# The second feed-forward's down projection: one float32 product per block in place of two products of float32r halves

## The chip, the cores and the metric

The kernel runs on the eight cores of one Trainium2 chip. Each core has its own engines: PE (TensorE: matmuls; PEld is its weight load, which overlaps), DVE (VectorE), ACT (ScalarE), POOL (GpSimd) and SP (SyncE, which issues DMAs here). The cores exchange nothing. The metric is the device time of the slowest core, in microseconds (us).

## The reference

Two layers of attention and a ternary-weight feed-forward, each followed by a residual addition and a layer norm, on a float32 input of 4 x 512 x 256. Only the last feed-forward is touched by the change:

```
def _L1_ffn_ref(x, w_gate_up, w_proj):            # H = 1024, D = 256
    ...
    gu = jnp.einsum('bsd,hd->bsh', x, wq_gu)      # wq_*: ternary per group of 64, times its scale
    gate, up = jnp.split(gu, 2, axis=-1)
    h = jax.nn.silu(gate) * up
    hn = rms_norm(h)
    wq_p = ternary_quant(w_proj)
    return jnp.einsum('bsh,dh->bsd', hn, wq_p)
...
x = _layernorm(x + _L0_attn_ref(...))
x = _layernorm(x + _L0_ffn_ref(...))
x = _layernorm(x + _L1_attn_ref(...))
x = _layernorm(x + _L1_ffn_ref(...))
```

## The kernel before

Two cores share a batch row of 512 tokens. In layer 0 both work on all 512 tokens; from the second attention's queries on each has two tiles of 128 tokens of its own (`OWN` = 2, `OT` = 256 tokens). Each engine has its own instruction list, written out by hand; counting semaphores order them. There is no planner: what is written first on an engine is run first.

The feed-forward is written once, as the class `Ffn`, and used twice: `f0` (layer 0, eight steps of which four belong to each half of the tokens) and `f1` (layer 1, `f.rms` true, four steps). A step t works on two of the eight blocks of 128 hidden channels and 256 tokens:

- PE, `up_gate`: 16 matmuls of 256 columns, the float16 high half and then the low half of x against the ternary weights `wug`, into two PSUM banks (up in columns 0 to 255, gate in 256 to 511). In `f1` three pairs of banks take turns (`f.ring` = 3).
- ACT: sigmoid of up into `fsig` (line 647). DVE: `ft` = up x sigmoid (663), then `fhf` = gate x `ft` (669), the hidden values in float32, in two buffers.
- For the down projection the hidden values are split: ACT writes `fhh`, the value rounded to float32r (634), and POOL `fhl` = `fhf` - `fhh` (569; of the last step DVE writes it). In `f1` ACT also writes the squares (640) and DVE adds them up over the steps (686).
- PE, `down`: for each of two token tiles and two channel blocks, one matmul with `fhh` and one with `fhl` as stationary operand against the same 256 columns of `wdn`; both accumulate in the tile's own bank. It waits for `f.hl`.

PE's order in `f1` is up_gate 0, 1, 2, 3, then down 0, 1, 2, then `square_sums` (the squares against two columns of ones, a first half of sums over the earlier steps and a second half of the last step), then down 3. ACT and POOL turn the sums into 1/rms (`frms`), and `added` (DVE, 694) waits for `frms` and for down 3, multiplies and adds into `yo`. Behind it stand the last layer norm (476 to 504) and the output's DMA.

A matmul whose operands are both F32R shows in the trace as one record; one on plain F32 operands shows as two records, each with its own weight load. PE's records have line 906 wherever the helper `mm` issues them, so they are told apart by their tiles. F32R and F32 tiles are both written "f32" by the trace on PE.

Of the kernel before, what the change touches and what calls it, by code (L numbers as in the profile page):

```python
# [16 lines left out]
F32 = mybir.dt.float32  # L17
# [3 lines left out]
ACT = mybir.ActivationFunctionType  # L21
ALU = mybir.AluOpType
# [3 lines left out]
P = 128  # L26
# [4 lines left out]
OT = OWN * P  # L31
# [5 lines left out]
NE = DE // P  # L37
# [161 lines left out]
def r(ap):  # L199

    return ap.bitcast(F32)

def build(nc, ins, out):
    ctx = ExitStack()
    with ctx:

        base = (nc.sbuf_base + 63) // 64 * 64
        where = {"common": base}

        def sb(region, name, shape, dt):
            size = 2 if dt in (F16, BF16) else 4
            n = size
            for x in shape[1:]:
                n *= x
            at = where[region]
            where[region] = at + (n + 31) // 32 * 32
            return nc.alloc_sbuf_tensor_at(name, list(shape), dt, offset=at)
# [25 lines left out]
        wdn = sb("common", "wdn", [P, NE, D], F32R)  # L244
# [75 lines left out]
        fsig = sb("ff", "fsig", [P, 2, S], F32)  # L320
        ft = sb("ff", "ft", [P, 2, S], F32)
        fhf = sb("ff", "fhf", [P, 2, S], F32)
        fhh = sb("ff", "fhh", [P, NE, S], F32R)
        fhl = sb("ff", "fhl", [P, NE, S], F32R)
        fsq = sb("ff", "fsq", [P, 2, S], F32)
        frms = sb("ff", "frms", [P, OWN], F32)
        where["a1"] = where["ff"]
        where["a1ff"] = top
        raw1 = sb("a1", "raw1", [P, NC, 1024], F32)
        wo1 = sb("a1", "wo1", [P, 2, 4, D], F32)  # L330
# [152 lines left out]
        def rstd_of(pool, f, w, hf):  # L483
            k = 2 * w + hf
            pool.wait_ge(f.stats[w], 3 * hf + 3)
            nc.gpsimd.tensor_tensor(rvar[:, k], bnmv[:, k, :, 1], epsc[:, 0:1].broadcast_to([P, 2]), ALU.add).then_inc(f.rstep[w], 1)
            nc.gpsimd.tensor_tensor(nmean[:, k], bnmv[:, k, :, 0], minus[:], ALU.mult)
            pool.wait_ge(f.rstep[w], 2 * hf + 1)
            nc.gpsimd.tensor_tensor(rstd[:, k], rvar[:, k], mhalf[:, 0:2], ALU.pow).then_inc(f.rstep[w], 1)  # L489
            pool.wait_ge(f.rstep[w], 2 * hf + 2)  # L490
            nc.gpsimd.tensor_tensor(nmean[:, k], nmean[:, k], rstd[:, k], ALU.mult).then_inc(f.rs[w], 1)

        def normalize(eng, f, w, hf):

            k = 2 * w + hf
            t = f.y[:, f.halves[hf], :][:, 0]
            eng.wait_ge(f.rs[w], hf + 1)
            nc.scalar.activation(t, t, ACT.Identity, scale=rstd[:, k, 0:1], bias=nmean[:, k, 0:1]).then_inc(f.norm[w], 1)
# [47 lines left out]
        def step_bank(f, t):  # L546

            return (2, 0, 6)[t % f.ring]

        def up_of(f, t):  # L550
            return ps[:, step_bank(f, t):step_bank(f, t) + 2, 0:OT]

        def gate_of(f, t):
            return ps[:, step_bank(f, t):step_bank(f, t) + 2, OT:2 * OT]

        def wide(b):
            return b.rearrange("p (e n) -> p e n", e=PER)

        def hidden(b, t):

            hf, k = divmod(t, HALF_STEPS)
            return b[:, PER * k:PER * (k + 1), bass.ts(hf, OT)]

        def squares_of(f, t):

            return fsq[:, min(t, 1)] if t < f.steps - 1 else ft[:, t % 2]

        def hidden_low(op, f, t):
            op.tensor_tensor(hidden(fhl, t), wide(fhf[:, t % 2]), r(hidden(fhh, t)), ALU.subtract).then_inc(f.hl, 1)  # L569

        def down_bank(hf):
            return 4 + 2 * hf

        def ffn_pool(pool, f, hook=nothing):
            for t in range(f.steps - 1):
                pool.wait_ge(f.hh, t + 1)
                hidden_low(nc.gpsimd, f, t)
                hook(t)
            if f.rms:
                pool.wait_ge(f.msq, 1)  # L580
                nc.gpsimd.tensor_tensor(frms[:], frms[:], mhalf[:, 0:OWN], ALU.pow).then_inc(f.msq, 1)
            rstd_of(pool, f, POST, len(f.halves) - 1)
# [16 lines left out]
        def down(pe, mm, f, t):  # L599

            hf, k = divmod(t, HALF_STEPS)
            pe.wait_ge(f.hl, t + 1)
            for i in range(2):
                o, tok = ps[:, down_bank(hf) + i, 0:D], bass.ts(2 * hf + i, P)
                for e in range(PER * k, PER * (k + 1)):
                    mm(o, fhh[:, e, tok], wdn[:, e], e == 0, False)
                    last = mm(o, fhl[:, e, tok], wdn[:, e], False, e == NE - 1)
            last.then_inc(f.down, 1)
# [22 lines left out]
        def ffn_act(act, f, hook=nothing):  # L631
            def high(t):
                act.wait_ge(f.h, t + 1)
                nc.scalar.activation(hidden(fhh, t), wide(fhf[:, t % 2]), ACT.Copy).then_inc(f.hh, 1)  # L634

            def squared(t):
                act.wait_ge(f.h, t + 1)
                if 2 <= t < f.steps - 1:
                    act.wait_ge(f.sqadd, t - 1)
                nc.scalar.activation(squares_of(f, t), fhf[:, t % 2], ACT.Square).then_inc(f.sq, 1)  # L640

            for t in range(f.steps + 1):
                if t < f.steps:
                    act.wait_ge(f.ug, t + 1)
                    if t >= 2:
                        act.wait_ge(f.t, t - 1)
                    nc.scalar.activation(wide(fsig[:, t % 2]), up_of(f, t), ACT.Sigmoid,
                                         scale=1.0 if f.rms else ffscale[:, 0:1]).then_inc(f.sig, 1)
                if t:
                    high(t - 1)  # L650
                    if f.rms:
                        squared(t - 1)
                hook(t)
            if f.rms:
                act.wait_ge(f.ssmm, 1)
                nc.scalar.activation(frms[:], ps[:, 0, 0:2 * OWN].rearrange("p (i n) -> p i n", n=2)[:, :, 0],
                                     ACT.Identity, scale=1.0 / DE, bias=epsc[:, 1:2]).then_inc(f.msq, 1)
            normalize(act, f, POST, len(f.halves) - 1)

        def ffn_dve(dve, f, hook=nothing):  # L660
            for t in range(f.steps):
                dve.wait_ge(f.sig, t + 1)
                nc.vector.tensor_tensor(wide(ft[:, t % 2]), up_of(f, t), wide(fsig[:, t % 2]), ALU.mult).then_inc(f.t, 1)
                dve.wait_ge(f.t, t + 1)
                if t >= 2:
                    dve.wait_ge(f.hl, t - 1)
                    if f.rms:
                        dve.wait_ge(f.sq, t - 1)
                nc.vector.tensor_tensor(wide(fhf[:, t % 2]), gate_of(f, t), wide(ft[:, t % 2]), ALU.mult).then_inc(f.h, 1)
                if f.rms and t >= 2:  # L670
                    squares_added(dve, f, t - 1)
                hook(t)
            dve.wait_ge(f.hh, f.steps)
            dve.wait_ge(f.hl, f.steps - 1)
            hidden_low(nc.vector, f, f.steps - 1)
            hook(f.steps)
            if f.rms:
                dve.wait_ge(f.msq, 2)
            added(dve, f, len(f.halves) - 1)

        def squares_added(dve, f, t):

            dve.wait_ge(f.sq, t + 1)
            if t >= 2:
                dve.wait_ge(f.sqadd, t - 1)
            nc.vector.tensor_tensor(fsq[:, 0], fsq[:, 0], fsq[:, 1], ALU.add).then_inc(f.sqadd, 1)

        def added(dve, f, hf):

            t = f.y[:, f.halves[hf], :]  # L690
            dve.wait_ge(f.down, HALF_STEPS * (hf + 1))
            if f.rms:
                for i in range(OWN):
                    last = nc.vector.scalar_tensor_tensor(t[:, i], ps[:, down_bank(hf) + i, 0:D], frms[:, i:i + 1], t[:, i], ALU.mult, ALU.add)
            else:
                last = nc.vector.scalar_tensor_tensor(t, ps[:, down_bank(hf):down_bank(hf) + 2, 0:D], ffscale[:, 7:8], t, ALU.mult, ALU.add)
            last.then_inc(f.add, 1)
            dve.wait_ge(f.add, hf + 1)
            stats(dve, f, POST, hf)
# [95 lines left out]
        def _(pool):  # L795
# [60 lines left out]
            def beside_ffn0(t):  # L856
                if t == HALF_STEPS + 1:
                    rstd_of(pool, f0, POST, 0)
                if t in (3, 6):
                    columns_low1(0, t - 3)  # L860

            ffn_pool(pool, f0, beside_ffn0)

            def rms1(m):
# [24 lines left out]
            for n in SLOTS_1:  # L889
# [8 lines left out]
                if piece_at1(n) is not None and piece_at1(n) not in VECTOR_PIECES1:  # L898
                    ffn_kept1(pool, nc.gpsimd, piece_at1(n))
            rstd_of(pool, f1, PRE, 0)  # L900
            ffn_pool(pool, f1)

        @block.tensor
# [369 lines left out]
        def _(act):  # L1273
# [133 lines left out]
            def beside_ffn0(t):  # L1407
# [8 lines left out]
                if t == 2 * HALF_STEPS:  # L1416
# [3 lines left out]
                    ffn_magnitudes1(0)  # L1420

            ffn_act(act, f0, beside_ffn0)
            act.wait_ge(s_sub, 1)

# [550 lines left out]
```

## Time and profile before

| what | value |
|---|---|
| median of 3 runs | 358.42 us (358.3 to 361.96) |
| the profiled execution | 362.02 us |
| its slowest core's span (core 0) | 360.2 us |
| spans of the other cores | 352.8 to 356.8 us |
| mean granted TensorE clock, core 0 | 0.927 |
| busy on core 0: PE, DVE, ACT, POOL | 302.4, 227.4, 195.1, 191.1 us |

### The profile page before, as it was taken

To read this page: it belongs to the slowest core of one execution; us is meant where nothing else is said; L and a number is where in the kernel's file an instruction comes from. 1 tells how busy PE (TensorE), PEld (TensorE's weight loads), DVE (VectorE), ACT (ScalarE), POOL (GpSimd) and SP (SyncE) were. 2 spreads that over 40 slices of the span, in tenths; PEclk is the share of its full clock that TensorE was granted. 3 is DMA by queue.
4 is the path that set the end of the run, shared out by engine and by line. 5 is a ranking of instruction groups with operands and counts; after the bars stand their busy time and mean duration, and the time that the engine had idled before them with its cause. 6 is when DMAs were issued, how large, how long until landed. Compare 5 with 4: busy or idle time off the path is not lost.

```text
span 360.2 us, 5853 instructions; the slowest of 8 cores (352.8 to 360.2 us)
## 1 busy us (share of the span) xinstructions
PE 302.4 (84%) x2078; PEld 250.2 (69%) x2078; DVE 227.4 (63%) x384; ACT 195.1 (54%) x474; POOL 191.1 (53%) x194
## 2 busy tenths in 40 slices
PE   0889438899999999999789785688999999886792
PEld 0767335678787787787678774567888888765582
DVE  2267485247797868434376878768869767674272
ACT  3234252983746565544445646365786648863360
POOL 0200780569194675994145518555877647783142
PEclk9967885999999999999899899799999999999695
DMA  6541896610101010003532320201100101000000
GB/s 203 183 153 29 234 288 224 203 34 2 31 0 32 0 32 0 2 2 115 238 110 67 100 77 0 89 29 59 61 0 2 58 2 59 0 2 2 0 2 29
DMA packets 13757, 24.78 MB, mean 69 GB/s; under 512 B 1952, under 2 KB 8992, under 8 KB 13600
## 3 DMA queue, kind: packets, MB, share of 16 engines
q1 hardware_dynamic: 13728, 24.40, 21.1%
q8 instruction: 17, 0.28, 0.4%
q14 instruction: 12, 0.10, 0.1%
HBM read 22.04 MB, written 0.26 MB: 62 GB/s over the span
## 4 chain that ended last, share of the span: by engine, by line
PE 43%; DVE 8%; POOL 4%; ACT 3%; issue 2%; POOLq 0%; DVEq 0%; ACTq 0%
PE ps L906 38%; PE ps L1011 1%; PE ps L1178 1%; PE ps L514 1%; PE ps L1200 1%; DVE ql L1815 1%; POOL fhl L569 1%; DVE yo L1828 1%; DVE bnst L476 1%; POOL rstd L489 1%; DVE fs L1835 1%; DVE w1l L1720 1%; DVE p L1797 0%; POOL wug L716 0%; DVE fm L710 0%
## 5 line engine op out<-in xcount | busy, mean ns | idle before, releaser
L1610 DVE TENSOR_REDUCE negm<-ps 128x2 f32<-128x1024 f32 (+3 forms) x32 | 26.3, 822 | 31.5 <-PE ps L906 31.4
L1317 ACT ACTIVATE E<-ps,negm 128x512 f32<-128x512 f32 (+3 forms) x64 | 33.2, 531 | 7.7 <-DVE negm L1610 7.3
L906 PE MATMUL ps<-kTh,qh 128*128 128x256 f32 (+2 forms) x64 | 25.0, 390 | 13.4 <-DVE ql L1663 12.1
L831 POOL TENSOR_TENSOR ql<-qf,qh 128x1024 fp32r<-128x1024 f32 x6 | 14.3, 2385 | 38.0 <-ACT qh L1336 38.0
L821 POOL TENSOR_TENSOR swp<-swp,sinq 64x1024 f32<-64x1024 f32 x7 | 16.6, 2366 | 22.2 <-DMA swp<-qf 21.8
L906 PEld LDWEIGHTS ps<-kTh,qh 128*128 128x128 f32 x64 | 12.5, 195 | 19.5 <-issue 18.1
L906 PE MATMUL ps<-pT,c 128*64 128x128 f32 x320 | 24.0, 280 | 0.9 <-DVE oT L1631 0.9
L710 POOL TENSOR_TENSOR fm<-fm,fs 128x512 bf16<-128x512 bf16 x10 | 11.6, 1160 | 23.6 <-DVE fm L1837 23.6
L1011 PE MATMUL ps<-ident,E 128*128 128x128 f32 x160 | 23.8, 281 | 0.0
L906 PE MATMUL ps<-v,pT 128*128 128x256 f32 x96 | 23.4, 379 | 0.0
L906 PEld LDWEIGHTS ps<-pT,c 128*64 128x64 f32 x320 | 17.3, 136 | 7.2 <-issue 7.2
L569 POOL TENSOR_TENSOR fhl<-fhf,fhh 128x512 fp32r<-128x512 f32 x10 | 12.7, 1275 | 17.4 <-ACT fhh L634 17.4
L906 PE MATMUL ps<-kTl,qh 128*128 128x256 f32 (+2 forms) x64 | 21.6, 338 | 0.0
L906 PE MATMUL ps<-kTh,ql 128*128 128x256 f32 (+2 forms) x64 | 21.6, 337 | 0.0
L1345 ACT ACTIVATE pT<-ps 128x512 f32<-128x512 f32 (+1 forms) x16 | 8.8, 548 | 22.0 <-PE ps L1011 22.0
L1433 ACT ACTIVATE E<-ps,negm 128x256 f32<-128x256 f32 (+1 forms) x32 | 18.5, 594 | 1.4 <-DVE negm L1782 1.3
L1326 ACT ACTIVATE qf<-ps 128x512 f32<-128x512 f32 x16 | 9.6, 599 | 17.3 <-PE ps L906 17.3
L1011 PEld LDWEIGHTS ps<-ident,E 128*128 128x128 f32 x160 | 18.5, 145 | 0.4 <-issue 0.3
L906 PEld LDWEIGHTS ps<-v,pT 128*128 128x128 f32 x96 | 17.1, 190 | 1.7
L822 POOL TENSOR_TENSOR qf<-qf,cosq 64x1024 f32<-64x1024 f32 x7 | 17.9, 2561 | 0.0
L825 POOL TENSOR_TENSOR qf<-qf,swp 64x1024 f32<-64x1024 f32 x7 | 17.3, 2472 | 0.5
L1782 DVE TENSOR_REDUCE negm<-ps 128x2 f32<-128x512 f32 (+1 forms) x16 | 15.3, 954 | 3.4 <-PE ps L906 3.1
(250 smaller groups left out, 1002.9 us busy)
## 6 DMA issues: line engine op xcount, KB each, us to landing
raw<-in_w1qkv SPq DMA_DIRECT2D x16, 256.0 KB, 2.8
wraw<-in_ffn SPq DMA_DIRECT2D x3, 1024.0 KB, 9.7
wraw<-in_ffn SPq DMA_DIRECT2D x1, 3072.0 KB, 12.1
rawqn<-in_w0qn SPq DMA_DIRECT2D x4, 512.0 KB, 3.5
rawo<-in_w0o SPq DMA_DIRECT2D x4, 512.0 KB, 5.7
swp<-qf SPq DMA_DIRECT2D x16, 128.0 KB, 2.4
wo<-in_w1o SPq DMA_DIRECT2D x4, 512.0 KB, 4.0
rawpe<-in_w0pe SPq DMA_DIRECT2D x4, 256.0 KB, 4.8
```

The lines of the kernel that those rows point to most:

```text
L569: op.tensor_tensor(hidden(fhl, t), wide(fhf[:, t % 2]), r(hidden(fhh, t)), ALU.subtract).then_inc(f.hl, 1)
L710: op.tensor_tensor(fm_, fm_, fs_, ALU.mult).then_inc(s_fwp, 1)
L821: nc.gpsimd.tensor_tensor(w_, w_, sinq[64:128, :].unsqueeze(1).broadcast_to([64, 2, S]), ALU.mult).then_inc(s_rope_mul, 1)
L822: nc.gpsimd.tensor_tensor(q_[64:128], q_[64:128], cosq[64:128, :].unsqueeze(1).broadcast_to([64, 2, S]), ALU.mult).then_inc(s_rope_mul, 1)
L825: nc.gpsimd.tensor_tensor(q_[64:128], q_[64:128], w_, ALU.add).then_inc(s_rope_out, 1)
L831: nc.gpsimd.tensor_tensor(ql0[:, at[0], at[1]], q_, r(qh0[:, at[0], at[1]]), ALU.subtract).then_inc(a0.projlo, 1)
L906: return nc.tensor.matmul(o, l, rr, start=start, stop=stop)
L1011: last = nc.tensor.transpose(o[:, bass.ts(k, P)], E0[:, n % 2, j, bass.ts(k, P)], ident[:])
L1317: last = nc.scalar.activation(E0[:, n % 2, j, 0:kw(i)], o[:, 0:kw(i)], ACT.Exp, bias=negm[:, n % 4, j:j + 1], accum_out=lsum[:, n % 8, j:j ...
L1433: last = nc.scalar.activation(E1[slot][:, j], o[:, 0:WIDTH1[slot]], ACT.Exp, bias=negm[:, n % 4, j:j + 1], accum_out=lsum[:, n % 8, j:j + 1])
L1610: nc.vector.tensor_reduce(negm[:, n % 4, :], o[:, :, 0:kw(unit0(n)[1])], axis=AX.X, op=ALU.max, negate=True).then_inc(a0.negmax, 1)
L1782: nc.vector.tensor_reduce(negm[:, n % 4, :], o[:, :, 0:WIDTH1[slot]], axis=AX.X, op=ALU.max, negate=True).then_inc(a1.negmax, 1)
```

## The change

In `f1` alone the hidden values go from DVE straight into a new float32 tile `fh1`, which holds all eight channel blocks and lies where `fhh` lies (a tile that `f1` no longer uses). `fhh`, `fhl` and `fhf` aren't written in `f1`: ACT's copy, POOL's subtraction (three steps) and DVE's (the last step) are left out, and the waits for them too. `down` issues one matmul on plain float32 operands (`fh1` and `wdn` read as float32) where it issued two on float32r operands, and waits for `f.h`, DVE's product, instead of `f.hl`. ACT squares from `fh1`. DVE's product no longer waits for a buffer, as every step has its own place in `fh1`. `f0` is unchanged.

```diff
+        hidden_at = where["ff"]
         fhh = sb("ff", "fhh", [P, NE, S], F32R)
...
+        where["h1"] = hidden_at
+        fh1 = sb("h1", "fh1", [P, NE, OT], F32)
...
+        def hidden_of(f, t):
+
+            return hidden(fh1, t) if f.rms else wide(fhf[:, t % 2])
...
             for t in range(f.steps - 1):
-                pool.wait_ge(f.hh, t + 1)
-                hidden_low(nc.gpsimd, f, t)
+                if not f.rms:
+                    pool.wait_ge(f.hh, t + 1)
+                    hidden_low(nc.gpsimd, f, t)
                 hook(t)
...
-            pe.wait_ge(f.hl, t + 1)
+            pe.wait_ge(f.h if f.rms else f.hl, t + 1)
             for i in range(2):
                 o, tok = ps[:, down_bank(hf) + i, 0:D], bass.ts(2 * hf + i, P)
                 for e in range(PER * k, PER * (k + 1)):
+                    if f.rms:
+                        last = mm(o, fh1[:, e, tok], r(wdn[:, e]), e == 0, e == NE - 1)
+                        continue
                     mm(o, fhh[:, e, tok], wdn[:, e], e == 0, False)
                     last = mm(o, fhl[:, e, tok], wdn[:, e], False, e == NE - 1)
...
-                nc.scalar.activation(squares_of(f, t), fhf[:, t % 2], ACT.Square).then_inc(f.sq, 1)
+                nc.scalar.activation(wide(squares_of(f, t)), hidden_of(f, t), ACT.Square).then_inc(f.sq, 1)
...
                 if t:
-                    high(t - 1)
                     if f.rms:
                         squared(t - 1)
+                    else:
+                        high(t - 1)
...
-                if t >= 2:
+                if t >= 2 and not f.rms:
                     dve.wait_ge(f.hl, t - 1)
-                    if f.rms:
-                        dve.wait_ge(f.sq, t - 1)
-                nc.vector.tensor_tensor(wide(fhf[:, t % 2]), gate_of(f, t), wide(ft[:, t % 2]), ALU.mult).then_inc(f.h, 1)
+                nc.vector.tensor_tensor(hidden_of(f, t), gate_of(f, t), wide(ft[:, t % 2]), ALU.mult).then_inc(f.h, 1)
...
-            dve.wait_ge(f.hh, f.steps)
-            dve.wait_ge(f.hl, f.steps - 1)
-            hidden_low(nc.vector, f, f.steps - 1)
+            if not f.rms:
+                dve.wait_ge(f.hh, f.steps)
+                dve.wait_ge(f.hl, f.steps - 1)
+                hidden_low(nc.vector, f, f.steps - 1)
```

## Rows read from the trace of the kernel before

**Rows 1.** Chain that ended last, 336 to 354 us: start, duration, what.

```profile
336.99 9.36 PE ps L906 x64
...
346.96 0.53 ACT fhh L634
...
347.56 1.29 POOL fhl L569
...
348.90 4.71 PE ps L906 x32
...
353.71 0.88 DVE yo L694 x2
```

**Rows 2.** Timeline of PE, 346 to 354 us: start, duration, engine, operation, wait before.

```profile
346.09 0.36 PE L906 MATMUL ps<-wdn,fhh 128*128 128x256 f32 x1
...
348.09 0.28 PE L906 MATMUL ps<-wdn,fhl 128*128 128x256 f32 x1
...
348.90 0.39 PE L906 MATMUL ps<-wdn,fhh 128*128 128x256 f32 x1 [0.53 <-POOL fhl L569]
...
349.95 0.95 PE L906 MATMUL ps<-ones,fsq 128*128 128x2 f32 x8
...
350.75 1.03 PE L906 MATMUL ps<-ones,ft 128*128 128x2 f32 x8
...
351.65 0.46 PE L906 MATMUL ps<-wdn,fhh 128*128 128x256 f32 x1
...
352.97 0.41 PE L906 MATMUL ps<-wdn,fhh 128*128 128x256 f32 x1
...
353.19 0.41 PE L906 MATMUL ps<-wdn,fhl 128*128 128x256 f32 x1
```

**Rows 3.** Timeline of plain float32 matmuls in the second attention, 325 to 328 us.

```profile
325.76 1.89 PE L906 MATMUL ps<-wo,oT 128*128 128x256 f32 x8
```

**Rows 4.** Tile wo, 300 to 361 us: count, then minimum, median, maximum ns.

```profile
L906 PE MATMUL ps<-wo,oT x40: 379/379/483, 301.3 to 330.6; 128*128 128x256 f32 x40
```

**Rows 5.** Timeline of DVE, ACT and POOL beside the down projection.

```profile
346.58 1.07 DVE L686 TENSOR_TENSOR fsq<-fsq 128x512 f32<-128x512 f32 x1
...
347.57 0.68 DVE L663 TENSOR_TENSOR ft<-ps,fsig 128x512 f32<-128x512 f32 x1
...
348.29 0.69 DVE L669 TENSOR_TENSOR fhf<-ps,ft 128x512 f32<-128x512 f32 x1
...
348.90 0.68 DVE L686 TENSOR_TENSOR fsq<-fsq 128x512 f32<-128x512 f32 x1
...
349.55 0.62 ACT L640 ACTIVATE ft<-fhf 128x512 f32<-128x512 f32 x1
...
352.16 0.69 POOL L581 TENSOR_TENSOR frms<-frms,mhalf 128x2 f32<-128x2 f32 x1 [3.32 <-ACT frms L656]
```

**Rows 6.** Stretches of core 0: busy us of each engine, granted clock, DMA.

```profile
core 0: us, PE busy (x) PEld busy (x) DVE busy (x) ACT busy (x) POOL busy (x), PEclk, DMA share, GB/s
...
211.50:214.50 3.00, 1.31 (x8) 0.84 (x8) 2.67 (x7) 1.31 (x3) 0.04 (x1) 1.00 0.00 0
...
250.00:300.00 50.00, 50.00 (x309) 43.81 (x309) 38.62 (x71) 35.67 (x98) 34.97 (x49) 1.00 0.07 23
...
348.30:351.60 3.30, 2.77 (x25) 2.70 (x24) 1.97 (x3) 1.23 (x3) 0.55 (x1) 1.00 0.00 0
351.70:353.60 1.90, 1.90 (x9) 1.60 (x8) 0.00 (x0) 0.26 (x1) 0.69 (x1) 0.52 0.00 0
```

**Rows 7.** A stretch of core 5, columns as in rows 6.

```profile
344.90:346.10 1.20, 1.19 (x6) 0.89 (x5) 0.00 (x0) 0.00 (x0) 0.69 (x1) 0.50 0.00 0
```

**Rows 8.** Timeline of PE, 23 to 44 us, at the lower clock.

```profile
23.75 2.77 PE L906 MATMUL ps<-rawk,rawqn 128*128 128x64 f32 x12
...
42.29 0.63 PE L906 MATMUL ps<-kTl,qh 128*128 128x512 f32 x1
42.71 0.63 PE L906 MATMUL ps<-kTh,ql 128*128 128x512 f32 x1
```

## The prediction, made before the changed kernel ran

> **What bounds the kernel now.** I read the chain of waits first, over the last 30 us only, as the change touches nothing before the second feed-forward. From 336.99 to 346.34 the chain is PE without a gap: the 64 records of up and gate. Then it leaves PE: ACT's rounding of step 2, POOL's subtraction of step 2 (1.29 us), back to PE at 348.90 for 32 records, and over to DVE's addition at 353.71 [rows 1]. So the reader is to see two things: PE is the bound of this stage, and the splitting of step 2 opens one hole in it.
>
> The timeline of PE gives the hole and the rates [rows 2]. The first two down steps are 16 records from 346.09, the last one starting at 348.09. The next record starts at 348.90; at the pace of the others it would have started at 348.21, so the hole is 0.69 us, of which the row calls 0.53 idle. Down 2 runs from 348.90, the sums of squares begin at 349.95, their second half at 350.75, down 3 at 351.65, and its last record is at 353.19, 0.41 long: PE is done at 353.60.
>
> The pace matters more. In down 0 and 1 the mean step is (348.09 - 346.09) / 15 = 0.133 us, gaps at the joints included, and 8 records of down 2 and its hand-over take 349.95 - 348.90 = 1.05, 0.131 each. In down 3 it is 353.19 - 352.97 = 0.22 us [rows 2]: the granted clock has gone from 1.00 to 0.50 at about 351.6 [rows 6]. Core 5 is at 0.50 in the same place [rows 7], and the other six cores show the same step of 0.21 to 0.22 us between their last records. What PE did in the 3.3 us ahead of that fall was thin: the hole, eight 256-column records, and 16 records of only two columns each, although the busy time reads 2.77 of 3.30 [rows 6].
>
> **The change part by part.**
>
> *The matmuls (added and removed).* Two float32r records per block become one plain float32 matmul, which is two records. The count stays at 32 records in the stage (4 steps x 4 blocks x 2); what changes is the length of one. The nearest row is the output projection of the second attention: plain float32, the same 128x128 stationary tile, the same 256 columns, the clock at 1.00, four matmuls in 8 records in 1.89 us [rows 3]; the last record's end is modelled at 0.379 us from its start [rows 4]. The step is (1.89 - 0.38) / 7 = 0.216 us, against 0.131. So a block costs 0.43 us instead of 0.26. The weight loads are as many as before and hide under the longer streams.
>
> TensorE's page in the Trainium skill ("TensorE: Matmul & The Clock Gate", section on the back-to-back issue gap) gives about 131 ns per matmul for a sustained stream of 512-column matmuls with their weight loads. If a float32 record of two passes over 256 columns went at that rate, the change would cost PE nothing; the row with 0.216 speaks against it, and I take the row.
>
> *The wait (removed).* Down 2 now waits for DVE's product of step 2, which was there when ACT's rounding of it began at 346.96 [rows 1], before down 0 had run far. The hole of 0.69 goes. Down 0 and 1 have their products by then as well.
>
> *Sum on PE, clock at 1.00 throughout.* Down 0 to 2: 24 x 0.216 = 5.18, from 346.09 to 351.27. Sums of squares: 351.65 - 349.95 = 1.70 as before, to 352.97. Down 3: 7 x 0.216 + 0.38 = 1.89, to 354.86. Before it was 353.60 [rows 2]. The difference is +1.26 us: down 0 to 2 took 349.95 - 346.09 - 0.69 = 3.17 of work and now takes 5.18, +2.01; the hole gives back 0.69; and down 3 is about as long as before (1.89 against 1.95), since before it ran at half the clock.
>
> *Joints between down steps*, a semaphore wait ahead of the first record: before, the step into down 1 takes about 0.03 more than the others; between the two groups of plain float32 ahead of rows 3 there was nothing to see. Bounds 0 to 0.05 each, three of them; I take 0, so +0.15 at most.
>
> *ACT, POOL, DVE (removed work).* ACT loses four copies (0.53 us of one on the chain), POOL three subtractions of 1.29 [rows 1], DVE a fourth. PE is ahead of none of them now, so their worth is nothing unless PE comes to wait: with the split gone, DVE's adding of squares, which takes 1.07 beside POOL's subtraction and 0.68 in the next step [rows 5], takes 0.68 in both. The last product, which ended at 348.98, then ends near 348.6; its squares, 0.62 long, near 349.3, where before they ended at 350.17 [rows 5]. PE wants them at 351.27. That is 2 us of cover; if it were gone, PE would wait, which is what bounds the cheap rival below.
>
> *Behind PE.* `frms` ended at 352.85 [rows 5], 1.2 us behind the sums; it moves with them to 354.15, still ahead of PE's new end at 354.86. DVE's addition, the norm and the DMA keep their lengths and move by 1.26. Nothing is moved past a queue: SP's list is the same, POOL's and ACT's are shorter. `fh1` lies inside a region that was written in this stage before, so no tile or address of another stage moves: 0.
>
> So the profiled execution goes from 362.02 to 363.28, and since the stage is the same on every core, the median from 358.42 to 359.7 (+0.35%). The profiled run stands 3.6 us above the median with one core 3.4 us behind the next; the edit doesn't bear on that.
>
> **The rivals.**
>
> *A. The clock falls ahead of down 3 here as well.* Before, it fell 5.5 us behind the start of down 0 (351.6 - 346.09), and the thin stretch of sums is still there. At 0.50 a float32r record of 512 columns takes 42.71 - 42.29 = 0.42 us [rows 8]; as many columns pass in a plain float32 record of two passes. Down 3 is then 7 x 0.42 + 0.63 = 3.6 instead of 1.89, the sum +1.26 + 1.7 = +3.0, the median 361.4. For it: all eight cores fell at this place. Against it: the hole is gone and the down work ahead of the sums is 65% denser; only 1.7 us are thin, and from 211.5 to 214.5 PE was busy 1.31 of 3.00 us and the clock stayed at 1.00 [rows 6].
>
> *B. Slower by more than 1%: the clock falls 5.5 us behind the start of down 0, as before.* That is now inside the sums (351.6, with 5.18 us of down in front), so some 13 of their 16 records run at half clock too. Short records at that clock take (2.77 - 0.35) / 11 = 0.22 us [rows 8], against 1.70 / 16 = 0.106 now: 13 x 0.11 = 1.4 us more. Sum +3.0 + 1.4 = +4.4, 362.8 (+1.2%). It passes 1% (3.6 us) if the fall catches at least six records of the sums. Against it: what lies ahead of 351.6 would be dense float32 and no longer thin.
>
> *C. The float32 record is as cheap as a float32r record* (or the operands are run in a reduced form, so that the change doesn't cost what plain float32 costs): 24 x 0.12 = 2.9, to 349.0; the second half of the sums waits for the squares at 349.3 and ends near 351.0; down 3, at the higher clock, ends near 352.0. That is 1.6 us less, 356.8 (-0.45%). Against it: [rows 3], same shapes.
>
> *D. A load limit holds the clock between its two levels* while all cores stream float32. Halfway, at 0.75, the stage's 32 x 0.216 = 6.9 us become 9.2, 2.3 more than the forecast: 362.0. Against it: in the 50 us from 250 on PE is busy 50.00 us, with much plain float32 in it, and the clock reads 1.00 [rows 6]. The same page of the Trainium skill, in its part on the clock gate, tells of such a limit at 13/16 of the full clock once three cores of a die run dense matmuls; by it the stage would be 1.6 us longer than the forecast. The row just named disagrees with it.
>
> **How the numbers follow.** Chances: forecast 0.79, A 0.09, B 0.04, C 0.05, D 0.03. A measurement of this kernel tells about 1% from no change (its own three runs are 1% apart). Only B is clearly beyond it, and A comes near it (0.84%); with the spread of the runs, which reaches 3.6 us above the median, I give slower by over 1% a chance of 0.10, faster by over 1% 0.02 and within 1% 0.88. The range takes in the forecast less the usual 0.4% between runs (358.3), the joints, A, D and nearly B: 358.3 to 362.6. C is left out.
>
> **What would show it.** Right: in the changed kernel's timeline 24 records `wdn,fh1` follow up and gate without a gap, 0.216 us apart, the sums start 5.2 us behind the first, down 3 is again 0.216 us apart at clock 1.00 and PE waits for nobody; no copy `fhh` or `fhl` in the last 25 us; PE's end 8.8 us behind the first down record instead of 7.5. Wrong: records 0.13 or 0.43 apart, the clock at 0.50 in down 3 or in the sums, or PE waiting for DVE's product or the squares. My forecast hangs on the clock above all: its level in down 3 is worth 1.7 us, more than the change itself.

## The result, and the profile after

The changed kernel takes 360.49 us (median of 22 runs) against 358.58 us of the kernel before (22 runs, same chip): ratio 1.0056, 95% interval 1.0033 to 1.0079. That is 2.0 us more (1.2 to 2.8). Three of these executions stand far above the rest (372.78 and 385.29 of before, 397.15 of the changed kernel, the last with a granted clock of 0.79 to 0.80 on the four cores of one die) and are left out of the ratio, as such runs are everywhere below. The forecast was 359.7 from 358.42, +1.3 us, with 358.3 to 362.6 as range. The profiled execution took 358.72 us, its slowest core 356.9; the cores lie between 354.9 and 356.9 us.

The slowest of eight cores is a noisy measure: which core is late changes from run to run. Below, the mean of all cores' spans over the runs is given beside the ratio.

The chain of the changed kernel on its slowest core (2), start, duration, what; it answers to [rows 1]:

```profile
332.96 17.33 PE ps L917 x112
350.30 0.03 issue
350.33 0.02 DVEq L702
350.35 0.04 issue
350.39 0.88 DVE yo L705 x2
```

PE no longer hands the chain to ACT and POOL and takes it back: from the first up and gate matmul to the last down matmul it is one piece of 17.33 us. The timeline of the same core, which answers to [rows 2] and [rows 5]:

```profile
341.43 5.35 PE L917 MATMUL ps<-wdn,fh 128*128 128x256 f32 x24
...
341.84 0.68 DVE L697 TENSOR_TENSOR fsq<-fsq 128x512 f32<-128x512 f32 x1
...
343.16 0.69 DVE L679 TENSOR_TENSOR fh<-ps,ft 128x512 f32<-128x512 f32 x1
343.76 0.68 DVE L697 TENSOR_TENSOR fsq<-fsq 128x512 f32<-128x512 f32 x1
343.88 0.63 ACT L651 ACTIVATE ft<-fh 128x512 f32<-128x512 f32 x1 [0.64 <-DVE fh L679]
...
346.61 0.95 PE L917 MATMUL ps<-ones,fsq 128*128 128x2 f32 x8
...
347.42 1.03 PE L917 MATMUL ps<-ones,ft 128*128 128x2 f32 x8
...
348.31 1.97 PE L917 MATMUL ps<-wdn,fh 128*128 128x256 f32 x8
...
348.83 0.70 POOL L589 TENSOR_TENSOR frms<-frms,mhalf 128x2 f32<-128x2 f32 x1 [17.98 <-ACT frms L668]
```

The 24 records of down 0 to 2 take 346.61 - 341.43 = 5.18 us, 0.216 each, and no wait stands among them. The sums take 1.70 as before, down 3 takes 1.97, and PE ends at 350.28, 8.85 us behind its first down record. The clock, by stretches of this core (PE busy, PEld, DVE, ACT, POOL, then the granted clock):

```profile
341.40:346.60 5.20, 5.20 (x26) 4.59 (x25) 3.01 (x5) 1.86 (x3) 0.00 (x0) 1.00 0.00 0
346.60:348.30 1.70, 1.70 (x17) 1.69 (x16) 0.00 (x0) 0.00 (x0) 0.00 (x0) 1.00 0.00 0
348.30:350.30 2.00, 1.98 (x10) 1.43 (x9) 0.00 (x0) 0.26 (x1) 0.70 (x1) 1.00 0.00 0
```

It stays at 1.00 through down 3, where it had fallen to 0.50 before [rows 6]. I measured the same distance, first down record to PE's end, on every core of each kernel: 7.25 to 7.56 us before (mean 7.44), 8.85 or 8.86 on all eight cores after. So the stage itself is 1.42 us longer: +1.31 by the start of the sums (5.18 us behind the first record against 3.87), nothing in the sums, and +0.1 in down 3. All experiments are read by this distance, and by DVE's start behind the first down record where something other than PE's end sets it.

### The profile page after: what moved, and what is told of

The parts are those of the page before. It is cut to its first block, busy times and chain, and to the rows that moved or that the text cites. A ratio compares the mean times of both kernels' runs of the same rounds, so it can differ in the third digit from the quotient of the medians.

```text
span 356.9 us, 5842 instructions; the slowest of 8 cores (354.9 to 356.9 us)
## 1 busy us (share of the span) xinstructions
PE 303.2 (85%) x2078; PEld 250.5 (70%) x2078; DVE 225.3 (63%) x383; ACT 193.6 (54%) x470; POOL 186.9 (52%) x191
## 4 chain that ended last, share of the span: by engine, by line
PE 44%; DVE 9%; POOL 3%; ACT 3%; issue 2%; POOLq 0%; DVEq 0%; ACTq 0%
PE ps L917 39%; PE ps L1022 1%; PE ps L1189 1%; PE ps L517 1%; PE ps L1211 1%; DVE ql L1826 1%; DVE yo L1839 1%; DVE bnst L479 1%; POOL rstd L492 1%; DVE fs L1846 1%; DVE w1l L1731 1%; DVE p L1808 0%; POOL wug L727 0%; DVE fm L721 0%; DVE fm L1848 0%
## 5 line engine op out<-in xcount | busy, mean ns | idle before, releaser
L917 PE MATMUL ps<-kTh,qh 128*128 128x256 f32 (+2 forms) x64 | 25.0, 390 | 11.8 <-DVE ql L1674 10.5
L1467 ACT ACTIVATE pT<-ps 128x256 f32<-128x256 f32 (+1 forms) x16 | 8.0, 499 | 16.6 <-PE ps L1189 16.6
```

The lines of the kernel that those rows point to most:

```text
L917: return nc.tensor.matmul(o, l, rr, start=start, stop=stop)
```

## The experiments

Seven kernels, each measured beside the kernel before. "Distance" is that from the first down record to PE's end; "cores" is the change of the mean span of all cores over the runs, against the kernel before in the same job (354.93 us in the first four, 355.05 in the last three).

| kernel | distance, us | DVE's start, mean, us | clock in down 3 | cores, us | ratio, 95% interval |
|---|---|---|---|---|---|
| before | 7.25 to 7.56 | 7.55 | falls on 8 cores | | |
| changed, again | 8.85 to 8.86 | 8.97 | 1.00 on 8 | +1.53 | 1.0050, 1.0010 to 1.0090 |
| split kept | 8.85 to 8.86 | 8.97 | 1.00 on 8 | +1.92 | 1.0064, 1.0025 to 1.0102 |
| no hole | 6.94 to 7.25 | 7.21 | falls on 8 | -0.43 | 0.9997, 0.9954 to 1.0039 |
| step 2 plain | 6.74 to 6.77 | 6.85 | 1.00 on 8 | -0.58 | 0.9989, 0.9943 to 1.0035 |
| step 3 plain | 9.15 to 9.23; 7.53 to 7.54 | 8.68 | 0.50 on 5; 1.00 on 3 | +1.26 | 1.0035, 1.0002 to 1.0068 |
| high half only | 5.68 to 5.69 | 6.21 | falls at or behind PE's end | -1.69 | 0.9964, 0.9929 to 0.9999 |
| dense sums | 6.75 to 6.78 | 6.92 | 1.00 on 8 | -0.61 | 0.9997, 0.9967 to 1.0026 |

From DVE's start to the end of the span the mean over the cores is 6.5 to 6.6 us in every kernel, so what moves in this stage moves DVE's start.

**The changed kernel again.**

> The changed kernel once more, unchanged, beside the others on the same chip. The forecast's sum says +1.3 us over the kernel before; the first comparison gave +2.0 us (1.2 to 2.8). If the difference is that of the stage alone, the median core moves by 1.3 to 1.5 us; if something else is later in the changed kernel, the median core moves by 1.8 or more.

The median core moves by 1.4 us (356.20 from 354.80) and the mean core by 1.53; the expectation asked for 1.8 or more if something else were late too. The ratio is 1.0050. So the cost is that of the stage. The intervals of both comparisons hold it.

**The split's work put back, the matmuls left plain.**

```diff
-            pe.wait_ge(f.h if f.rms else f.hl, t + 1)
+            pe.wait_ge(f.hl, t + 1)
...
-                    if f.rms:
-                        squared(t - 1)
-                    else:
-                        high(t - 1)
+                    high(t - 1)
+                    if f.rms:
+                        squared(t - 1)
```

and POOL's and DVE's subtractions with their waits as before, reading `fh1`, which lies over a dead tile of the attention here.

> The changed kernel with the split's work put back (ACT's copies, POOL's and DVE's subtractions, and down waiting for the low half), while the matmuls stay plain float32 from fh1; the halves are computed and not used. Theory of the prediction (PE's longer records are all of the cost, and the split's work is hidden under them): the low half of step 2 is there 2.8 us behind the first down record, two plain float32 down steps last 3.5 us, so PE waits for nothing; PE's end stands 8.8 to 8.9 us behind its first down record as in the changed kernel, and the time is that of the changed kernel within 0.3 us, 1.3 us above the kernel before. Rival (the removed wait and work gave something back in the changed kernel): a hole ahead of down 2 or of the sums, PE's end 9.2 to 9.6 behind, the time 0.4 to 0.7 us above the changed kernel.

Its slowest core (1), timeline:

```profile
344.71 5.35 PE L916 MATMUL ps<-wdn,fh 128*128 128x256 f32 x24
...
345.13 1.05 DVE L696 TENSOR_TENSOR fsq<-fsq 128x512 f32<-128x512 f32 x1
...
346.10 1.27 POOL L576 TENSOR_TENSOR fhl<-fh,fhh 128x512 fp32r<-128x512 f32 x1 [0.47 <-ACT fhh L644]
...
351.59 1.97 PE L916 MATMUL ps<-wdn,fh 128*128 128x256 f32 x8
```

Down 2 waits for a low half that ends at 347.37, 2.66 us behind the first record; its own turn comes at 344.71 + 16 x 0.216 = 348.17. The distance is that of the changed kernel to 0.01 us. So leaving the split's work out bought nothing in the changed kernel: the plain matmuls alone are the cost. The mean of its cores is 0.4 us above that of the changed kernel, the lower edge of what the rival asked for; but no hole opened and distance and DVE's start are equal, so I take the 0.4 us as the error of such a mean (nine runs here, twelve there).

**Short records without the hole.**

```diff
-            pe.wait_ge(f.hl, t + 1)
+            if f.rms and t == 2:
+                pe.wait_ge(f.hh, 3)
+            else:
+                pe.wait_ge(f.hl, min(t + 1, 3) if f.rms else t + 1)
...
-                    last = mm(o, fhl[:, e, tok], wdn[:, e], False, e == NE - 1)
+                    last = mm(o, (fhh if f.rms and t == 2 else fhl)[:, e, tok], wdn[:, e], False, e == NE - 1)
```

> The kernel before, with the low half of step 2 left out: POOL doesn't compute it, and down 2 multiplies the high half twice, so PE has as many float32r records as before and waits for ACT's rounding only. Theory of the prediction (the hole is worth its 0.69 us): PE's end 6.8 us behind the first down record instead of 7.4 to 7.5. Rival 1 (the hole is partly covered): the sums wait for DVE's last addition of squares, about 3.5 us behind the first down record, and their second half for ACT's last squares at 4.1; PE gains 0.3 to 0.4 us only, the end at 7.1. Rival 2 (the hole is what lets the clock fall): the granted clock stays at 1.00 through down 3, which then lasts 1.1 instead of 1.95 us, and the end is 0.8 us earlier still.

PE on its slowest core (3):

```profile
344.53 1.10 PE L910 MATMUL ps<-wdn,fhh 128*128 128x256 f32 x8
345.96 1.05 PE L910 MATMUL ps<-ones,fsq 128*128 128x2 f32 x8 [0.33 <-DVE fsq L690]
346.88 1.03 PE L910 MATMUL ps<-ones,ft 128*128 128x2 f32 x8
347.77 0.36 PE L910 MATMUL ps<-wdn,fhh 128*128 128x256 f32 x1
347.97 0.28 PE L910 MATMUL ps<-wdn,fhl 128*128 128x256 f32 x1
...
348.74 0.41 PE L910 MATMUL ps<-wdn,fhh 128*128 128x256 f32 x1
348.95 0.41 PE L910 MATMUL ps<-wdn,fhl 128*128 128x256 f32 x1
```

As the high half of step 2 counts twice, this kernel computes another result; it is for timing alone. Down 2 follows at once, and then PE waits for DVE's addition of squares: the hole has moved. The mean distance is 7.10, a gain of 0.34 us where the row had shown a hole of 0.69. Rival 1 holds. The last records are 0.21 apart, so the clock falls in down 3 without the hole ahead of down 2, and rival 2 didn't happen. It isn't ruled out by this run alone, as half of the idle time is still there, as a wait of 0.33 ahead of the sums.

**Step 2 alone in plain float32.**

```diff
+                    if f.rms and t == 2:
+                        last = mm(o, wide(fhf[:, 0])[:, e - PER * k, tok], r(wdn[:, e]), e == 0, e == NE - 1)
+                        continue
                     mm(o, fhh[:, e, tok], wdn[:, e], e == 0, False)
```

> The kernel before, with step 2 alone in plain float32, straight from DVE's product; steps 0, 1 and 3 keep the two float32r halves. Down 2 then has 8 records 0.216 apart where the hole and 8 short records stood: 16 short records 2.1 us, down 2 1.7, sums 1.7, so down 3 starts 5.55 us behind the first down record as before. If the dense work in place of the hole keeps the clock at 1.00 (theory: what decides is how thin the stretch ahead is), down 3 lasts 1.1 us, PE ends at 6.65, and the norm factor, 1.2 us behind the sums, is ready at 6.75 and sets DVE's start: 0.7 us faster than before. If the clock falls all the same (rival: the sums of two columns alone do it), PE ends at 7.4 to 7.5 and the time is that of before within 0.2 us.

ACT's copy and POOL's subtraction of step 2 are left out with it. Its slowest core (6):

```profile
342.37 0.36 PE L914 MATMUL ps<-wdn,fhh 128*128 128x256 f32 x1
...
344.50 1.89 PE L914 MATMUL ps<-wdn,fhf 128*128 128x256 f32 x8
346.23 0.95 PE L914 MATMUL ps<-ones,fsq 128*128 128x2 f32 x8
347.04 1.03 PE L914 MATMUL ps<-ones,ft 128*128 128x2 f32 x8
347.93 0.36 PE L914 MATMUL ps<-wdn,fhh 128*128 128x256 f32 x1
...
348.72 0.28 PE L914 MATMUL ps<-wdn,fhh 128*128 128x256 f32 x1
348.84 0.28 PE L914 MATMUL ps<-wdn,fhl 128*128 128x256 f32 x1
...
349.22 0.88 DVE L702 SCALAR_TENSOR_TENSOR yo<-ps,frms,yo 128x256 f32<-128x256 f32 x2 [2.56 <-POOL frms L582]
```

Down 3 starts 5.56 us behind the first record, just where it did before, but its records are 0.12 apart instead of 0.21: the clock stays at 1.00 on all eight cores. DVE's addition then starts at 349.22 and waits for the norm factor from POOL, no longer for PE. So the plain records in the place of the hole cost nothing, and the gain is the clock's. The kernel keeps both halves of the precision, and its cores are 0.6 us faster, which the ratio can't tell from no change.

**Step 3 alone in plain float32.**

```diff
+                    if f.rms and t == 3:
+                        last = mm(o, wide(fhf[:, 1])[:, e - PER * k, tok], r(wdn[:, e]), e == 0, e == NE - 1)
+                        continue
                     mm(o, fhh[:, e, tok], wdn[:, e], e == 0, False)
```

> The kernel before, with step 3 alone in plain float32 (down 3, behind the sums of squares); steps 0 to 2 keep their two halves, so everything ahead of down 3 is as before, the hole too. If the clock falls 5.6 to 6.0 us behind the first down record as in the kernel before, down 3 runs 8 plain records at half clock, 0.42 to 0.43 apart: 3.5 us instead of 1.95, PE's end 8.9 to 9.1 us behind the first down record instead of 7.44, the cores 1.5 us slower. That is as much as the whole change costs with four plain steps, since there the clock stays. If plain records cost less at half clock, or the clock stays, PE's end is at 7.4.

ACT's copy and DVE's subtraction of step 3 are left out with it. Its slowest core (6), where the clock fell:

```profile
350.01 3.66 PE L914 MATMUL ps<-wdn,fhf 128*128 128x256 f32 x8
```

its stretch (the clock is the first figure behind POOL):

```profile
350.20:353.40 3.20, 3.20 (x8) 2.21 (x7) 0.00 (x0) 0.25 (x1) 0.69 (x1) 0.50 0.00 0
```

and core 0, where it didn't:

```profile
344.72 1.97 PE L914 MATMUL ps<-wdn,fhf 128*128 128x256 f32 x8
```

The same eight records take 3.66 us at half clock and 1.97 at full clock: 1.69 us, the 1.7 of rival A. Five cores lost it and three didn't. One plain step behind the fall is dearer (9.2) than four plain steps that keep the clock (8.86). On the three that kept it, the clock had risen at another moment against the stage: 4.1 us ahead of the first down record on two of them and 5.3 on the third, against 4.5 to 4.7 on the five. That the moment decides is what these eight cores suggest; no run changed it by itself. It doesn't explain the other kernels: the rise was 4.2 to 4.6 us ahead on the eight cores of the kernel before, which all lost the clock, and 4.4 to 4.7 on the eight of "step 2 plain", which all kept it. In the changed kernel it was 4.3 to 4.7 on seven cores and 5.4 on the core shown.

**The high half only.**

```diff
-        fh1 = sb("h1", "fh1", [P, NE, OT], F32)
+        fh1 = sb("h1", "fh1", [P, NE, OT], F32R)
...
-                        last = mm(o, fh1[:, e, tok], r(wdn[:, e]), e == 0, e == NE - 1)
+                        last = mm(o, fh1[:, e, tok], wdn[:, e], e == 0, e == NE - 1)
```

> The changed kernel with the tile fh1 in float32r: DVE rounds the product as it writes it, and down has one float32r matmul per block, 16 records in all in place of 32. It leaves out the low halves, so the hidden values keep float32r's precision only. Theory (with short records PE isn't the bound of the stage): down 0 and 1 last 1.0 us, down 2 0.5; the sums wait for DVE's addition of squares, which is there 3.1 to 3.5 us behind the first down record, and end at about 4.9; down 3 ends at 5.6, and the norm factor, 1.2 us behind the sums, sets DVE's start at about 6.2, 1.3 us ahead of the kernel before and 2.7 ahead of the changed one. Rival (PE stays the bound): PE's end at 4.0.

ACT takes the squares of the rounded values too.

Its slowest core (7):

```profile
342.48 1.67 PE L917 MATMUL ps<-wdn,fh 128*128 128x256 f32 x12
...
345.64 1.05 PE L917 MATMUL ps<-ones,fsq 128*128 128x2 f32 x8 [1.49 <-DVE fsq L697]
...
347.45 0.72 PE L917 MATMUL ps<-wdn,fh 128*128 128x256 f32 x4
...
347.96 0.69 POOL L589 TENSOR_TENSOR frms<-frms,mhalf 128x2 f32<-128x2 f32 x1 [17.33 <-ACT frms L668]
348.69 0.88 DVE L705 SCALAR_TENSOR_TENSOR yo<-ps,frms,yo 128x256 f32<-128x256 f32 x2 [3.10 <-POOL frms L589]
```

PE is no longer the bound: it waits 1.49 us for the squares, and DVE waits for the norm factor. DVE starts 6.21 us behind the first record, as expected (before: 353.71 - 346.09 = 7.62). This kernel takes 0.9964 of the time before, with an interval that ends just below 1, and its cores are 1.7 us faster. It pays with the precision of float32r in the hidden values.

**Dense sums.**

```diff
-                        last = mm(ps[:, 0, 2 * i:2 * i + 2], wide(squares_of(f, b * (f.steps - 1)))[:, e, bass.ts(i, P)], ones[:, 0:2], first, end)
+                        last = mm(ps[:, 0, bass.ts(i, P)], wide(squares_of(f, b * (f.steps - 1)))[:, e, bass.ts(i, P)], ones[:], first, end)
```

> The kernel before, with the sums of squares taken against all 128 columns of ones in place of two: the same 16 records, which at the higher clock should still start 0.10 to 0.11 us apart, as their weight loads set the pace. Nothing else is changed, the hole and the two halves stay. If what counts for the clock is how many columns PE streams (theory), it stays at 1.00, down 3 lasts 1.1 instead of 1.95 us, PE's end is at 6.6 instead of 7.44 behind the first down record, the norm factor sets DVE's start at 6.8, and the cores are 0.7 us faster. Rival: only the sort of the matmul or the hole counts and the clock falls as before: PE's end at 7.4, or later if the wider sums take longer.

Its slowest core (0):

```profile
348.81 1.05 PE L906 MATMUL ps<-ones,fsq 128*128 128x128 f32 x8
...
349.70 1.06 PE L906 MATMUL ps<-ones,ft 128*128 128x128 f32 x8
...
350.51 0.36 PE L906 MATMUL ps<-wdn,fhh 128*128 128x256 f32 x1
...
351.31 0.28 PE L906 MATMUL ps<-wdn,fhh 128*128 128x256 f32 x1
...
351.42 0.28 PE L906 MATMUL ps<-wdn,fhl 128*128 128x256 f32 x1
```

and the stretch that answers to the one of 3.30 us in [rows 6], as far behind the first down record:

```profile
347.16:350.46 3.30, 2.75 (x24) 2.69 (x24) 1.97 (x3) 1.24 (x3) 0.55 (x1) 1.00 0.00 0
```

The sums take 350.51 - 348.81 = 1.70 us with 128 columns as with two, and the clock holds on all eight cores, with the split and POOL's wait in place. On two of them the clock had risen 4.1 and 5.3 us ahead of the first down record, where "step 3 plain" kept it with thin sums too; the other six, at 4.4 to 4.7, are the evidence. So the hole isn't enough for the fall, and wider sums alone prevent it. The thin sums aren't enough either: "step 2 plain" has them and keeps the clock. Before, both come together; a fuller step 2 or wider sums each suffice to keep the clock, and moving half of the idle time away ("no hole") doesn't. The gain is down 3's half clock, cut short by the norm factor.

## Why the prediction was right, and where its sizes were off

**The record's length** (0.216 us, read from the output projection [rows 3, 4]) was exact: 5.18 us for 24 records, forecast 5.18. The Trainium skill's rate of 131 ns for a sustained stream of 512-column matmuls ("TensorE: Matmul & The Clock Gate", section on the back-to-back issue gap) isn't what these traces show: single float32r records of 512 columns in the kernel before start 0.23 us apart at clock 1.00 (from 293.29 to 294.45 us), and the plain records of 256 columns 0.216. The formula that the same section of the Trainium skill gives for a matmul by itself, N / 2.4 + 2.5 ns, makes an estimate of 218 ns if a plain record is read as two passes over its 256 columns, and the 216 ns agree with it.

**Down 3** took 1.97, forecast 1.89: the first record behind the sums costs 0.08 more, as the float32 group behind a wait in the attention did (1.99 at 329.02 against 1.89). That is the joint into down 3, for which the forecast took 0 and allowed 0.05; the joints into down 1 and 2 cost nothing. (Before, the joint into down 1 had cost 0.13: 0.03 ahead of its first record, which the forecast counted, and 0.10 behind it.) It's the only term of PE's sum that was off; PE's end was forecast 8.77 us behind its first record and came at 8.85.

**The base** was core 0's distance, 7.51; the eight cores' mean is 7.44. The forecast had the fall 5.5 us behind the first down record; the granted clock changes 5.7 us behind it on core 0 and between 5.65 and 6.0 on the eight, and the later it falls the shorter the distance (7.56 on the first, 7.25 on the last). With the mean as base and the longer down 3, +1.42 instead of +1.26. The interval of the measured +2.0 (1.2 to 2.8) holds either. The cores' mean in the repeat, +1.53, leaves 0.1 us that no row places.

**The hole.** The sum on PE treated it as 0.69 us given back. As a sum over PE that holds, but it isn't what the wait was worth: with the short records its removal gains 0.34, as the next wait stands behind it, and with the plain ones its return costs nothing. The forecast named the squares as next in line, yet set their limit only in rival C.

**The squares' cover** was right: the last squares were there at 344.51, 3.1 us behind the first record (forecast 3.2), and PE wanted them at 347.42, for the second half of the sums. So the cover was 2.9 us; the forecast's 2 us went by the first half, which doesn't read them. The addition of squares fell from 1.07 to 0.68 us with POOL's subtraction gone, as forecast, and was 1.05 again with it back.

**The clock** stayed, as the forecast with its chance of 0.79 had it. The reason given, a denser stretch ahead of down 3, is borne out on the kernel before: "step 2 plain" and "dense sums" both stream more in the same time and keep the clock, and "no hole" doesn't. In the changed kernel itself nothing was taken away again to see the clock fall. Rival A was priced right (1.69 us where the clock was at half) and didn't happen; with it, by estimate (8.85 + 1.69), all eight cores would have stood near 10.5. Rival B didn't happen on any core. Rival C didn't happen either (0.216 a record, not 0.12). Its price was a little off: it had PE's end at 352.0, 5.9 us behind the first down record, and left `frms` out, while in "high half only", which runs at float32r's pace with one product, the norm factor sets DVE's start at 6.21. That two products at that pace would end there too is an estimate; no run has them. Rival D: no clock between 0.50 and 1.00 held in the stage.

## What to carry to other kernels

One plain float32 matmul is not cheaper than the two float32r products it replaces: per block of 256 columns it is 0.43 us against 0.24. In the step whose halves arrive late it cost nothing here, as it filled a wait. Before counting a wait as a gain, take the next waiting instruction behind it on the same engine. Where a stream of dense matmuls is broken by a short thin one, look at the clock in what follows: a change that costs PE time can give part of it back there.

## What the runs showed of the hardware

- With sixteen matmuls of two columns each ahead of down 3 PE was busy 2.77 of 3.30 us [rows 6], and yet the clock fell to 1.2 GHz on all eight cores; with 128 columns in each of them, in the same 1.70 us, it stayed at 2.4 GHz on all eight, and PE was busy 2.75 of 3.30 us. The profile's busy time doesn't tell the two apart. The Trainium skill ("TensorE: Matmul & The Clock Gate", section on the clock gate) has the clock follow how busy PE has been lately; read as the profile's busy time, these two kernels don't bear it out.
- The same program kept the clock on three cores and lost it on five ("step 3 plain"), for 1.6 to 1.7 us between cores. The cores that kept it differ in when the clock last rose; that this is the cause isn't shown by a run of its own. One core's trace isn't enough to price such a stage.
- A DVE addition of 128x512 in float32 took 0.68 us alone and 1.05 to 1.08 us when it started beside a POOL subtraction of the same size. In three kernels (before, "split kept", "step 2 plain") it ended 0.55 us behind the end of that subtraction, so how much longer it takes depends on how much of the subtraction is left. DVE's product of the same size, which reads PSUM, kept its 0.69 us beside the same subtraction (345.98 in the kernel before).
